# Four output buffers and one register load a unit in the last stage, output low terms bank by bank, routing counts by prefix sums

## The chip, the core and the metric

The kernel runs on one core of one Trainium2 chip. The time is that of one execution on the device, in microseconds (us). The core has five engines with instruction streams of their own: TensorE (PE in the profile, with its weight loads as PEld), VectorE (DVE), ScalarE (ACT), GpSimd (POOL) and SyncE (SP, which here only issues transfers). The engines wait for each other through semaphores that the kernel sets by hand.

## The reference, cut to what matters

The input `x` has 32 batches of 512 rows of 256 numbers. The first half is a pre-norm transformer block behind a plain layer norm, with a residual around the whole; the second picks one of eight 256 x 256 matrices for each position of the sequence.

```python
h0 = layernorm(x)
h = layer_norm(h0, ln1_w, ln1_b)                 # rows of 256
q, k, v = h @ Wq + bq, h @ Wk + bk, h @ Wv + bv  # 16 heads of 16
attn = softmax(q k^T / 4 + band(128))            # causal, window of 128
y = h0 + (attn v) @ Wo + bo
y = y + gelu(layer_norm(y, ln2_w, ln2_b) @ W1 + b1) @ W2 + b2
x = x + y
expert = argmax(position_code @ sign(tile_sigs).T)   # one of 8 for each of the 512 positions
out = x + layernorm(x) @ W[expert].T + b[expert]
```

The expert depends on the position alone, so its table is the same for all 32 batches.

## The kernel before, in words

The batches are pipelined by hand. `iteration(b, c, d, ahead)` exists once for each engine and interleaves the scores and the attention of batch b with the output projection and the feed-forward of batch c = b - 1 and the last products of batch d = b - 2. Batches 0, 1 and 31 are written out, batches 2 to 30 run in a hardware loop, and one more call without a b finishes batch 31. The order of each engine's work is the order of these calls; an engine that waits holds up all that is behind the wait.

Products that need more than one pass's precision are split: a factor is kept as a high part (`_h`) and a low part (`_l`), and high x high, high x low and low x high are summed. In the output projection (`project_out`, line 1405, through `split_product`, products on line 1329) ScalarE first rounds the transposed context to `cn_h` (line 691), VectorE then makes `cn_l` (line 991), and TensorE adds six products for each quarter of the rows, two of them with `cn_l`; the first `cn_l` product waits for `cTl_done`. Two calls fill two banks, each with two halves. VectorE adds each bank to the residual (`after_attention`, line 1048), takes the row statistics, GpSimd takes the power and norms four tiles (`norm2`, lines 531 and 536), and TensorE transposes them (`n2_transposes`, line 1441).

Batch 0 has no feed-forward beside it. There VectorE's row maxima (`head_max`, lines 1081 and 1088) alternate with TensorE's scores (line 1432): the scores of a head wait until the maxima of the head two before it are done. In between stand the biases folded through the weights (`output_bias`, `hidden_bias`, line 1286) and the routing: `route_scores` and `route_choice` find a one-hot of the expert for each position, `route_ranks` (lines 1302 and 1305, 14 products) counts how many earlier positions chose the same expert, and the steps behind it build the table that sorts the 512 positions by expert (`route_expert`, `route_slots`, `route_table`). A product of this number type is two instructions on TensorE, so `route_ranks` issues 28.

The finished rows of each batch go to a buffer in memory through indirect stores on GpSimd (`store`, line 597), already sorted by expert, four positions of all 32 batches to a group of 128 rows.

The last stage runs over 34 units of four such groups. For each unit: SP loads the rows (line 470, eight buffers); VectorE takes the statistics (`row_stats`, lines 1211 and 1215); ScalarE the root (`unit_sqrt`, line 796); VectorE scale and shift (`scale_shift`, lines 1225 and 1227); ScalarE norms four tiles (`unit_norm`, line 806); TensorE transposes them (`unit_transposes`, line 1336); ScalarE copies the result out (`unit_copy`, line 815); TensorE multiplies each group by its expert's matrix (`unit_products`, bias on line 1687, product on 1689), where the number of the expert is read into a register with one load for each group (line 1685); VectorE adds the residual half a unit at a time into one of two output buffers (`unit_out`, line 1238, behind a copy of the row numbers on line 1234); and GpSimd scatters the four groups with one indirect transfer each (`scatter`, line 665). VectorE's order for unit n is the statistics of unit n + 3, the output of unit n, scale and shift of unit n + 3; ScalarE's is copy n + 1, root n + 3, norm n + 2; TensorE's is transposes n + 1, products n. `unit_out` waits until the scatters of unit n - 2 have landed, because it writes their buffer again. `scatter` waits for both halves of the unit.

Of the kernel before, what the change touches and what calls it, by code (L numbers as in the profile page):

```python
# [28 lines left out]
P = 128  # L29
# [25 lines left out]
DEPTH = 8  # L55
NUNIT = -(-(-(-(L + NE * (SLOTS - 1)) // SLOTS)) // RUN)
# [44 lines left out]
def build(nc, x, Wq, bq, Wk, bk, Wv, bv, Wo, bo, W1, b1, W2, b2, ln1_w, ln1_b, ln2_w, ln2_b,  # L101
          sigs, We, be, consts, at, scratch, out):
    ctx = ExitStack()
    with ctx:
# [67 lines left out]
        scatter_rows = sb("scatter_rows", [P, 2, RUN], I32)  # L172
# [28 lines left out]
        b1_mm = sem("b1_mm")  # L201
        route_mm = sem("route_mm")
# [111 lines left out]
        p2_scatter = [sem(f"p2_scatter{i}") for i in range(2)]  # L314
# [27 lines left out]
        rows_out = [x_b2, x2]  # L342
# [23 lines left out]
        NFIRST, NLOAD = 12, 8  # L366
# [11 lines left out]
        def _(sp):  # L378
# [111 lines left out]
        def _(pool):  # L490
# [167 lines left out]
            def scatter(n, i):  # L658
# [3 lines left out]
                pool.wait_ge(p2_out, 2 * n + (P2_LEAD + 2))  # L662
                apart(pool, "Pool")
                for j in range(RUN):
                    nc.gpsimd.indirect_dma_start(
                        out, bass.IndirectOffsetOnAxis(ap=scatter_rows[:, i % 2, j:j + 1].bitcast(U32), axis=0),
                        rows_out[i % 2][:, j, :], None,
                        bounds_check=NB * L - 1, oob_is_err=False).then_inc(p2_scatter[i % 2], 16)
# [7 lines left out]
            for i in range(2):  # L676
                pool.wait_ge(p2_scatter[i], 16 * RUN * (NUNIT // 2))
# [3 lines left out]
        def _(act):  # L681
# [158 lines left out]
        def _(dve):  # L840
# [77 lines left out]
            def hidden_bias():  # L918
                dve.wait_ge(b1_mm, 2)
                link(nc.vector.tensor_tensor(b1_col[:, :], mix_bank[1][:, 0:NM], b1_col[:, :], ALU.add))  # L920

            def route_choice():
# [10 lines left out]
                nc.vector.tensor_tensor(r_onehot, r_cand, spread(r_small[:, 1, :]), ALU.is_equal).then_inc(route_dve, 1)  # L933
# [799 lines left out]
```

## Time and profile before

| what | value |
|---|---|
| time, median of 3 runs | 2343.55 us (2343.43 to 2343.89) |
| the profiled execution | 2342.44 us |
| its span, first to last instruction | 2340.7 us |
| TensorE busy | 2265.2 us, 97% of the span |
| VectorE busy | 1676.0 us, 72% |
| GpSimd busy | 1418.7 us, 61% |
| ScalarE busy | 1203.1 us, 51% |
| mean granted TensorE clock | 0.983 |
| chain that ended last | PE 83%, DVE 5%, issue 5%, ACT 3%, POOL 2% |

The span is divided into three stretches. The first 105 us are the start and batch 0. The loop and the written-out batches follow, up to about 2127 us, where the last store lands. The rest, some 213 us, is the last stage. Times of single rows count from the start of the span. "[0.25 <-POOL normed L536]" behind a row says that the engine stood idle for 0.25 us ahead of it and what ended that; "issue" there is time in which the engine waited for nothing that the profile shows. A row with "x4" is four instructions merged, and its duration runs from the first to the last of them.

### The profile page before, as it was taken

Reading aid. Unit: us, or ns where it says so; the run is one execution under the profiler, and the core shown is the slowest. Engines: PE = TensorE matmul, PEld = TensorE weight load, DVE = VectorE, ACT = ScalarE, POOL = GpSimd, SP = SyncE. Lnnn points to the kernel's source line nnn. Section 1 sums busy time; section 2 is a strip of 40 time slices with the busy share of each in tenths; the row PEclk is TensorE's granted clock in tenths of the full one; section 3 lists DMA queues with packets and bytes.
Section 4 is the critical chain, followed back from the end, with each engine's and each line's share of the span. In section 5 each row is a group of like instructions: output and inputs, shape, how many; then the busy total and the mean of one; then the engine's idle time right before and its main releaser. Section 6 shows DMA issues by size and latency. Waiting matters only on the chain.

```text
span 2340.7 us, 54857 instructions
## 1 busy us (share of the span) xinstructions
PE 2265.2 (97%) x15488; PEld 1829.7 (78%) x15489; DVE 1676.0 (72%) x4896; ACT 1203.1 (51%) x2204; POOL 1418.7 (61%) x2357
## 2 busy tenths in 40 slices
PE   7799999999999999999999999999999999997997
PEld 6577788887888878788887788878788887776775
DVE  5877777777777777777777777777777777744664
ACT  2455554545555555554545555555554545544654
POOL 3456665556665566665556665566665556652766
PEclk7899999999999999999999999999999999998999
DMA  6334455445444444455455534444455445433552
GB/s 171 56 79 98 93 106 109 103 106 109 106 88 96 95 95 95 93 107 109 103 106 109 106 88 96 95 95 95 93 106 109 103 106 109 97 70 129 191 186 96
DMA packets 153805, 246.03 MB, mean 105 GB/s; under 512 B 36258, under 2 KB 96034, under 8 KB 153762
## 3 DMA queue, kind: packets, MB, share of 16 engines
q1 hardware_dynamic: 141092, 211.96, 42.8%
q0 software_dynamic: 12672, 33.58, 4.1%
q8 instruction: 19, 0.31, 0.1%
q14 instruction: 22, 0.18, 0.0%
HBM read 58.76 MB, written 52.43 MB: 48 GB/s over the span
## 4 chain that ended last, share of the span: by engine, by line
PE 83%; DVE 5%; issue 5%; ACT 3%; POOL 2%; DMA 1%; SPq 1%; DVEq 0%; POOLq 0%; ACTq 0%
PE ffn_bank L1329 23%; PE ffn_bank L1481 17%; PE score_bank L1432 9%; PE score_bank L1498 8%; PE mix_bank L1517 8%; PE mix_bank L1329 4%; PE score_bank L1329 3%; PE score_bank L1362 2%; PE ffn_bank L1689 2%; ACT probs L736 1%; PE mix_bank L1441 1%; PE score_bank L1689 1%; DVE cn_l L991 1%; PE mix_bank L1388 1%; DVE nT_l L991 1%
## 5 line engine op out<-in xcount | busy, mean ns | idle before, releaser
L736 ACT ACTIVATE probs<-score_bank 128x512 f32<-128x512 f32 (+1 forms) x1024 | 480.1, 555 | 183.0 <-PE score_bank L1498 182.9
L612 POOL TENSOR_SCALAR_AFFINE_SELECT probs<-probs 128x256 f32<-128x256 f32 x1280 | 567.3, 485 | 10.3 <-ACT probs L736 10.1
L1481 PE MATMUL ffn_bank<-w,hidden 128*128 128x256 f32 x2048 | 501.3, 381 | 0.0
L1481 PEld LDWEIGHTS ffn_bank<-w,hidden 128*128 128x128 f32 x2048 | 365.4, 190 | 39.9
L1088 DVE TENSOR_REDUCE row_max<-score_bank 128x2 f32<-128x256 f32 x1024 | 381.9, 414 | 0.0
L1081 DVE COPY_PREDICATED score_bank<-wraps_half,score_bank 128x128 f32<-128x128 uint32 x1024 | 250.3, 290 | 141.8 <-PE score_bank L1432 135.7
L721 ACT ACTIVATE hidden<-ffn_bank,b_col 128x512 f32<-128x512 f32 x256 | 176.2, 688 | 324.5 <-PE ffn_bank L1329 324.5
L1025 DVE COPY_PREDICATED probs<-wraps,v_ones 128x256 f32<-128x256 uint32 x512 | 284.0, 619 | 80.0 <-ACT probs L736 79.6
L1432 PE MATMUL score_bank<-k_stack,q_pad 96*128 96x192 f32 (+2 forms) x2048 | 322.7, 288 | 13.7 <-DVE row_max L1088 10.4
L1432 PEld LDWEIGHTS score_bank<-k_stack,q_pad 96*128 96x128 f32 x2048 | 297.5, 196 | 45.0 <-DVE row_max L1088 8.5
L1498 PE MATMUL score_bank<-q_pad,k_stack 98*128 98x512 f32 (+1 forms) x1024 | 317.8, 411 | 0.7 <-ACT probs L736 0.5
L531 POOL TENSOR_TENSOR per_tile<-per_tile,minus_half 128x4 f32<-128x4 f32 x32 | 33.2, 1039 | 465.5 <-DVE per_tile L1065 465.5
L1498 PEld LDWEIGHTS score_bank<-q_pad,k_stack 98*128 98x128 f32 x1024 | 178.6, 189 | 76.4 <-ACT probs L736 46.9
L691 ACT ACTIVATE cn_h<-mix_bank 128x512 fp32r<-128x512 f32 x128 | 69.5, 595 | 324.2 <-PE mix_bank L1441 313.3
L1517 PE MATMUL mix_bank<-probs,v_ones 128*32 128x256 f32 (+1 forms) x4096 | 233.6, 357 | 1.9 <-POOL probs L612 1.9
L1517 PEld LDWEIGHTS mix_bank<-probs,v_ones 128*32 128x32 f32 x4096 | 113.5, 109 | 114.9 <-issue 41.8
L509 POOL TENSOR_TENSOR scale<-var,minus_half 128x8 f32<-128x8 f32 x32 | 53.6, 1675 | 242.9 <-DVE var L866 242.2
L1329 PE MATMUL ffn_bank<-cn_h,w_h 128*128 128x512 f32 x512 | 169.2, 411 | 0.2 <-ACT cn_h L691 0.2
L1329 PE MATMUL ffn_bank<-cn_h,w_l 128*128 128x512 f32 x512 | 161.6, 397 | 0.0
L1329 PE MATMUL ffn_bank<-cn_l,w_h 128*128 128x512 f32 x512 | 160.7, 395 | 0.0
L1108 DVE COPY ctxT<-mix_bank 128x512 f32<-128x512 f32 x128 | 87.5, 684 | 49.3 <-PE mix_bank L1517 49.2
L991 DVE TENSOR_TENSOR cn_l<-mix_bank,cn_h 128x512 fp32r<-128x512 f32 x128 | 82.4, 686 | 54.3 <-ACT cn_h L691 54.3
(200 smaller groups left out, 4010.2 us busy)
## 6 DMA issues: line engine op xcount, KB each, us to landing
q_pad<-q_h SPq DMA_DIRECT2D x512, 128.0 KB, 2.4
k_stack<-k_h SPq DMA_DIRECT2D x512, 64.0 KB, 2.0
q_pad<-q_l SPq DMA_DIRECT2D x256, 128.0 KB, 2.4
attended<-shape_constants SPq DMA_DIRECT2D x32, 544.0 KB, 10.1
x_in<-in_L_attn_x SPq DMA_DIRECT2D x32, 512.0 KB
k_stack<-k_l SPq DMA_DIRECT2D x256, 64.0 KB, 2.0
hidden<-attended SPq DMA_DIRECT2D x18, 512.0 KB, 4.0
ctxT<-attended SPq DMA_DIRECT2D x8, 512.0 KB, 4.1
```

The costliest lines, as they stand in the source:

```text
L612: done = nc.gpsimd.affine_select(out=block[:, s], in_=block[:, s], compare_op=ALU.is_ge, fill=0.0, base=0 if sign == 1 else WINDOW - P, pa ...
L721: nc.scalar.activation(hidden[:, m, :], ffn_bank[(m + 1) % 2][:, :], ACT.Gelu_apprx_tanh, bias=b1_col[:, m:m + 1]).then_inc(gelu_done, 1)
L736: nc.scalar.activation(probs[:, p % 4, 4 * P * kc:4 * P * kc + n], score_bank[kc][:, 0:n], ACT.Exp, scale=SCALE).then_inc(exp_done, 1)
L991: nc.vector.tensor_tensor(lo[:, k, :], banks[k][:, :], hi[:, k, :].bitcast(F32), ALU.subtract)\
L1025: last = nc.vector.copy_predicated(same, both(wraps[:, :]), both(zeros[:, :]))
L1081: nc.vector.copy_predicated(keys[:, :, 0:HALF], wraps_half[:, :].unsqueeze(1).broadcast_to([P, 2, HALF]), keys[:, :, P:P + HALF]).then_inc ...
L1088: last = nc.vector.tensor_reduce(row_max[:, p, i:i + 2], keys[:, :, 0:P], AX_X, ALU.max)
L1329: last = mm(out, lhsT, rhs, start=i == 0, stop=i == len(terms) - 1)
L1432: last = mm(bank[:, c0 + lo:c0 + P + HALF], q_pad[0:MAX_ROW, p, P * i:P * i + P], k_stack[0:MAX_ROW, p, HALF * (i - 2) + lo:HALF * (i + 1) ...
L1481: last = mm(bank[:, D * (t % 2):D * (t % 2) + D], hidden[:, m, P * t:P * t + P], w2[:, m, :], start=m == 0, stop=m == NM - 1)
L1498: mm(score_bank[kc][:, 0:2 * n], k_stack[0:MAX_ROW + 2, p, P * kc:P * kc + P], q_pad[0:MAX_ROW + 2, p, 2 * P * kc:2 * q1], start=True, sto ...
L1517: last = mm(mix_bank[g % 2][32 * j:32 * j + 32, P * kc:P * kc + n], v_ones[:, kc, VW * (4 * g + j):VW * (4 * g + j) + 32], cols[:, :, j % ...
```

## The change

In the last stage there are four output buffers in place of two (two new ones lie on the space of the raw expert biases), and `scatter` waits for each half of a unit by itself. TensorE reads the four expert numbers of a unit with one call ahead of its products. ScalarE's first calls come in another order. `bias_rows`, which writes on VectorE the expert biases that the products read, moves ahead of the last batch's outputs.

In the output projection the high products of both halves of a bank come first, then the low ones; only the first low one waits.

In the routing VectorE forms the running sums of the one-hots over the four tiles, so `route_ranks` needs three products in place of 14. `hidden_bias` is split: its first half stays, its second moves behind the second transposes of the maxima and into another bank, and VectorE adds it behind `route_table`. The expert comparisons are spread over the first four of the masks, two at a time, in place of one at each of seven. Two of SP's small loads (`ln2_w`, `ln2_b`) move behind the loads that the first weights wait for.

```diff
+NOUT = 4
...
-        rows_out = [x_b2, x2]
+        rows_out = [x_b2, x2] + [staged[:, HL + unit_cols * i:HL + unit_cols * (i + 1)].rearrange("p (j d) -> p j d", j=RUN)
+                                 for i in range(2)]
...
-        NFIRST, NLOAD = 12, 8
+        NFIRST, NLOAD = 10, 10
...
-            for i, v in enumerate((ln1_w, ln1_b, ln2_w, ln2_b)):
+            for i, v in enumerate((ln1_w, ln1_b)):
...
             sp.dma_start(cst, consts).then_inc(loaded, 16)
+            for i, v in enumerate((ln2_w, ln2_b)):
+                sp.dma_start(ln_col[:, 2 + i, :], col(v, KD), allow_slow_non_contiguous=True).then_inc(loaded, 16)
...
-                pool.wait_ge(p2_out, 2 * n + (P2_LEAD + 2))
-                apart(pool, "Pool")
                 for j in range(RUN):
+                    if j % 2 == 0:
+                        pool.wait_ge(p2_out, 2 * n + (P2_LEAD + 1 + j // 2))
+                        apart(pool, "Pool")
...
             unit_sqrt(0, 0)
+            unit_norm(0, 0)
             unit_sqrt(1, 1)
-            unit_norm(0, 0)
-            unit_sqrt(2, 2)
             unit_norm(1, 1)
             unit_copy(0, 0)
+            unit_sqrt(2, 2)
...
-                nc.vector.tensor_tensor(r_onehot, r_cand, spread(r_small[:, 1, :]), ALU.is_equal).then_inc(route_dve, 1)
+                link(nc.vector.tensor_tensor(r_onehot, r_cand, spread(r_small[:, 1, :]), ALU.is_equal))
+                nc.vector.memset(r_cand[:, 0, :], 0.0)
+                link(nc.vector.tensor_copy(r_cand[:, 1, :], r_onehot[:, 0, :]))
+                link(nc.vector.tensor_tensor(r_cand[:, 2, :], r_cand[:, 1, :], r_onehot[:, 1, :], ALU.add))
+                link(nc.vector.tensor_tensor(r_cand[:, 3, :], r_cand[:, 2, :], r_onehot[:, 2, :], ALU.add))
+                nc.vector.tensor_tensor(r_groups, r_cand[:, 3, :], r_onehot[:, 3, :], ALU.add).then_inc(route_dve, 1)
...
-                if isinstance(b, int) and b == 0 and p > 0:
-                    route_expert(p)
+                if isinstance(b, int) and b == 0 and 1 <= p <= NE // 2:
+                    for e in range(2 * p - 1, min(2 * p + 1, NE)):
+                        route_expert(e)
...
                 if b is None:
                     outputs(d, 1)
+                    bias_rows()
...
                     outputs(c, 1)
-                    bias_rows()
...
                         route_table()
+                        hidden_bias(1)
...
-                    dve.wait_ge(p2_scatter[i % 2], n0 * (16 * RUN // 2) + 16 * RUN * (i // 2))
+                    dve.wait_ge(p2_scatter[i % NOUT], n0 * (16 * RUN // NOUT) + 16 * RUN * (i // NOUT))
...
-                for c in range(NT):
-                    for c2 in range(c + 1):
-                        mm(ffn_bank[0][:, NE * c:NE * c + NE], const("before") if c2 == c else const("ones"),
-                           r_onehot[:, c2, :], start=c2 == 0, stop=c2 == c)
...
+                ranks = ffn_bank[0][:, 0:NE * NT]
+                mm(ranks, const("before"), r_onehot.rearrange("p c e -> p (c e)"), start=True, stop=False)
+                mm(ranks, const("ones"), r_cand.rearrange("p c e -> p (c e)"), start=False, stop=True)
+                mm(ffn_bank[0][:, NE * NT:NE * NT + NE], const("ones"), r_groups, start=True, stop=True).then_inc(route_mm, 1)
...
                 until(pe, cTh_done, c, KD)
+                for low in range(2):
+                    if low and u == 0:
+                        until(pe, cTl_done, c, KD)
+                    for r in range(2):
+                        rows = slice(P * (2 * u + r), P * (2 * u + r) + P)
+                        terms = [(cn_l[:, k, rows], wo_h[:, k, :]) for k in range(KD)] if low else \
+                            [(cn_h[:, k, rows], w[:, k, :]) for w in (wo_h, wo_l) for k in range(KD)]
...
-                    if c is None and m == 1:
-                        hidden_bias(1)
...
                     max_transposes(b, 1)
+                    if c is None:
+                        hidden_bias(1)
...
+                _, experts = nc.values_load_multi_w_load_instructions(
+                    unit_expert[0:1, bass.ds(n * RUN, RUN)], engines=[mybir.EngineType.PE], min_val=0, max_val=NE - 1)
                 pe.wait_ge(p2_copied, n * KD + KD)
...
-                    e = pe.value_load(unit_expert[0:1, bass.ds(n * RUN + j, 1)], min_val=0, max_val=NE - 1)
+                    e = experts[j]
```

## Rows read from the trace of the kernel before

**Rows 1.** Waits of the batch loop, 200 to 2050 us: total, times, longest.

```profile
PEld score_bank L1329 <- DVE cn_l L991: 8.5, 29, 0.3
```

**Rows 2.** One loop iteration in order of time: start, us, engine, line, operation [idle before].

```profile
1069.16 0.68 DVE L1048 TENSOR_TENSOR x<-score_bank,x 128x512 f32<-128x512 f32 x1
...
1074.04 2.16 POOL L536 TENSOR_SCALAR normed<-x,per_tile 128x256 f32<-128x256 f32 x4 [0.21 <-POOL per_tile L531]
...
1076.26 0.20 PEld L1441 LDWEIGHTS mix_bank<-ident,normed 128*128 128x128 f32 x2 [0.25 <-POOL normed L536]
```

**Rows 3.** Last stage: the scatters on GpSimd and VectorE's wait for them.

```profile
2150.48 0.97 POOL L665 DMA_INDIRECT out_rows<-x_b,scatter_rows  x1 [24.39 <-DVE x_b L1238]
...
2154.31 0.97 POOL L665 DMA_INDIRECT out_rows<-x_b,scatter_rows  x1 [0.30 <-issue]
...
2158.95 0.17 DVE L1234 COPY scatter_rows<-row_index 128x4 int32<-128x4 int32 x1 [2.62 <-DMA out_rows<-x_b,scatter_rows]
...
2161.37 0.97 POOL L665 DMA_INDIRECT out_rows<-x_b,scatter_rows  x1 [0.98 <-DVE x_b L1238]
...
2335.44 0.97 POOL L665 DMA_INDIRECT out_rows<-x,scatter_rows  x1 [0.30 <-issue]
```

**Rows 4.** Last stage, units 0 to 2: TensorE's weight loads and VectorE's outputs.

```profile
2148.91 0.69 DVE L1238 TENSOR_TENSOR x_b<-ffn_bank,hidden 128x512 f32<-128x512 f32 x1 [1.27 <-PE ffn_bank L1689]
...
2151.34 0.19 PEld L1687 LDWEIGHTS score_bank<-k_stack,all_ones 128*128 128x128 f32 x1
...
2152.32 0.19 PEld L1687 LDWEIGHTS score_bank<-k_stack,all_ones 128*128 128x128 f32 x1
...
2153.72 0.69 DVE L1238 TENSOR_TENSOR x<-score_bank,hidden 128x512 f32<-128x512 f32 x1 [1.26 <-PE score_bank L1689]
...
2153.88 0.86 PEld L1336 LDWEIGHTS mix_bank<-ident,x 128*128 128x128 f32 x8 [0.60 <-ACT x L806]
...
2154.98 0.19 PEld L1687 LDWEIGHTS ffn_bank<-k_stack,all_ones 128*128 128x128 f32 x1 [0.24 <-issue]
...
2156.10 0.19 PEld L1687 LDWEIGHTS ffn_bank<-k_stack,all_ones 128*128 128x128 f32 x1 [0.27 <-issue]
```

**Rows 5.** Line 1685, the register load: duration in ns, min/median/max.

```profile
L1685 PEldq TENSOR_LOAD <-unit_expert x136: 297/306/737, 2141.6 to 2327.0; - x136
```

**Rows 6.** Start of the kernel: a load's issue on SP, GpSimd's first norm.

```profile
6.96 0.43 SPq L388 DMA_DIRECT2D columns<-shape_constants  x1
...
8.73 4.29 POOL L522 TENSOR_SCALAR normed<-x_in,per_tile,scale 128x256 f32<-128x256 f32 x4 [0.23 <-POOL scale L509]
```

**Rows 7.** Batch 0, TensorE and VectorE.

```profile
44.44 3.46 PE L1286 MATMUL mix_bank<-ln_col,probs 128*128 128x1 f32 x16
...
48.70 4.32 PE L1302 MATMUL ffn_bank<-hidden 128*128 128x8 f32 x20
...
55.88 0.49 DVE L1081 COPY_PREDICATED score_bank<-wraps_half,score_bank 128x128 f32<-128x128 uint32 x2 [5.68 <-PE score_bank L1432]
```

**Rows 8.** Start of the last stage, VectorE and ScalarE.

```profile
2133.75 0.16 DVE L1227 SCALAR_TENSOR_TENSOR row_max<-mv,row_max 128x4 f32<-128x4 f32 x1
...
2135.79 2.06 ACT L806 ACTIVATE normed<-hidden,row_max 128x256 f32<-128x256 f32 x4
...
2140.14 1.05 ACT L815 ACTIVATE w<-mix_bank 128x512 f32<-128x512 f32 x2
```

**Rows 9.** The last batch: VectorE's first residual sum, the last two stores, VectorE beside them.

```profile
2085.39 0.69 DVE L1048 TENSOR_TENSOR x<-score_bank,x 128x512 f32<-128x512 f32 x1 [1.40 <-PE score_bank L1329]
...
2121.52 1.52 POOL L597 DMA_INDIRECT attended<-y,y_rows  x1 [4.63 <-DVE y L1103]
...
2122.96 2.28 DVE L1119 TENSOR_TENSOR k_stack<-probs,k_stack 1x2048 fp32r<-1x2048 f32 x1
...
2123.35 2.74 POOL L597 DMA_INDIRECT attended<-y,y_rows  x1 [0.30 <-issue]
```

**Rows 10.** Line 597, the last batch's stores, from issue to landing.

```profile
DMA to landing us min/median/max: 2.4/2.5/4.2
```

More of the change, by code:

```diff
@@ L201, in build @@
         b1_mm = sem("b1_mm")
+        b1_done = sem("b1_done")
         route_mm = sem("route_mm")
@@ L313, in build @@
         P2_LEAD = 4
-        p2_scatter = [sem(f"p2_scatter{i}") for i in range(2)]
+        p2_scatter = [sem(f"p2_scatter{i}") for i in range(NOUT)]
         HL = NE * KD * D
@@ L675, in _ @@
                 scatter(NUNIT - TAIL + i, i)
-            for i in range(2):
-                pool.wait_ge(p2_scatter[i], 16 * RUN * (NUNIT // 2))
+            for i in range(NOUT):
+                pool.wait_ge(p2_scatter[i], 16 * RUN * len(range(i, NUNIT, NOUT)))
         @block.scalar
@@ L1230, in unit_out @@
             def unit_out(n, i, n0):
-                if not (isinstance(n, int) and n < 2):
-                    dve.wait_ge(p2_scatter[i % 2], n0 * (16 * RUN // 2) + 16 * RUN * (i // 2))
-                nc.vector.tensor_copy(scatter_rows[:, i % 2, :], row_index[:, bass.ds(n * RUN, RUN)])\
+                if not (isinstance(n, int) and n < NOUT):
+                    dve.wait_ge(p2_scatter[i % NOUT], n0 * (16 * RUN // NOUT) + 16 * RUN * (i // NOUT))
+                nc.vector.tensor_copy(scatter_rows[:, i % NOUT, :], row_index[:, bass.ds(n * RUN, RUN)])\
                     .then_inc(p2_scatter_rows, 1)
@@ L1285, in hidden_bias @@
                     for k in range(KD):
-                        last = mm(mix_bank[1][:, m:m + 1], w1_raw[:, k, P * m:P * m + P], ln_col[:, 3, k:k + 1],
+                        last = mm((mix_bank, ffn_bank)[part][1][:, m:m + 1], w1_raw[:, k, P * m:P * m + P], ln_col[:, 3, k:k + 1],
                                   start=k == 0, stop=k == KD - 1)
@@ L1299, in route_ranks @@
                 pe.wait_ge(route_dve, 1)
-                for c in range(NT):
-                    for c2 in range(c + 1):
-                        mm(ffn_bank[0][:, NE * c:NE * c + NE], const("before") if c2 == c else const("ones"),
-                           r_onehot[:, c2, :], start=c2 == 0, stop=c2 == c)
-                for c in range(NT):
-                    last = mm(ffn_bank[0][:, NE * NT:NE * NT + NE], const("ones"), r_onehot[:, c, :], start=c == 0,
-                              stop=c == NT - 1)
-                last.then_inc(route_mm, 1)
+                ranks = ffn_bank[0][:, 0:NE * NT]
+                mm(ranks, const("before"), r_onehot.rearrange("p c e -> p (c e)"), start=True, stop=False)
+                mm(ranks, const("ones"), r_cand.rearrange("p c e -> p (c e)"), start=False, stop=True)
+                mm(ffn_bank[0][:, NE * NT:NE * NT + NE], const("ones"), r_groups, start=True, stop=True).then_inc(route_mm, 1)
             def route_rows():
@@ L1406, in project_out @@
                 until(pe, cTh_done, c, KD)
-                for s in range(2):
-                    cols = slice(P * (2 * u + s), P * (2 * u + s) + P)
-                    last = split_product(score_bank[2 + u][:, D * s:D * s + D], [
-                        (cn_h[:, k, cols], cn_l[:, k, cols], wo_h[:, k, :], wo_l[:, k, :]) for k in range(KD)],
-                        rows=True, low=lambda: until(pe, cTl_done, c, KD))
+                for low in range(2):
[5 more added lines that the diff above has]
+                            [(cn_h[:, k, rows], w[:, k, :]) for w in (wo_h, wo_l) for k in range(KD)]
+                        for i, (lhsT, rhs) in enumerate(terms):
+                            last = mm(score_bank[2 + u][:, D * r:D * r + D], lhsT, rhs,
+                                      start=not low and i == 0 and r == 0, stop=bool(low) and i == KD - 1 and r == 1,
+                                      skip_group_check=True)
                 last.then_inc(attn_ready, 1)
```

23 lines of the change are left out of this document (14 added, 9 removed).

## The prediction

> **What bounds the kernel now.** I read the busy shares first (TensorE, PE, hardly ever rests, so only what lies on its path can pay), then the waits of the batch loop, then one loop iteration in order of time, and last the same view of the last stage, the start, batch 0 and the last batch.
>
> In the loop, PE's weight loads wait 0.3 us an iteration for `cn_l`, the low part of the context that VectorE makes, in the output projection [rows 1]. A second wait, for GpSimd's `normed`, follows 8.5 us later. Between the two stands a chain that does not need PE: VectorE's residual sum starts with no wait ahead of it, and four GpSimd operations deliver their last tile at 1074.04 + 2.16 = 1076.20, just when PE loads it, after 0.25 of idle time [rows 2].
>
> The last stage runs 34 units, and four loops of about equal length close there.
> - Buffers: the unit that reuses an output buffer issues its first scatter 2161.37 - 2150.48 = 10.89 us after the unit two before it; in between VectorE waits 2.62 for the fourth scatter to land [rows 3]. That is 5.45 a unit.
> - Norm: from the last output of a unit (2148.91) to the transposes whose norm stood behind it (2153.88) 4.97 us, the last 0.60 with PE idle. From there 1.10 to the first product (0.24 of it idle on issue), three products 1.12 apart now, and 1.40 from the last one to its output (2152.32 to 2153.72) [rows 4]. Together 10.83 for two units, 5.41 a unit.
> - PE's own order: 4 x 1.12 and about 0.9 for the transposes, 5.4. Between two products stand the register load, 0.306 us in the median [rows 5], and its address and check.
> - GpSimd: (2154.31 - 2150.48) / 3 = 1.277 us a scatter [rows 3], 5.11 a unit.
>
> From the end of unit 0's last output, 2148.91 + 0.69 = 2149.60, to the end of the span, 2340.7, are 191.1 us. The last scatter is issued at 2335.44 [rows 3], so 5.26 of them follow it.
>
> **The change part by part.** The sum is made against the profiled execution, 2342.44 us. The median of the runs shown is 1.1 us above it, and I carry the difference over to that median.
>
> *Start.* Two of SP's loads move behind the last that the first weights wait for. An issue is 0.43 us [rows 6] and a short gap, so VectorE's weight split may start up to 1.0 earlier. The path is GpSimd's first norm, which takes 4.29 [rows 6] where the same four operations take 2.16 in the loop [rows 2]; the split runs beside it. Less overlap gives back 0.2 to 1.0. I take **0.5**, since the step ahead of the norm would now meet the split.
>
> *Batch 0.* PE loses 16 bias instructions, 3.46 us, and 22 of 28 in the ranks: 20 take 4.32 [rows 7], so 22 take 4.75. VectorE gets five small operations of 0.16 (such a price is in [rows 8]) to 0.2, about 1.0, in a stretch where it later waits 5.68 for PE [rows 7]. That wait is what goes; next late is VectorE's own row of maxima, so I credit 5.7 and not PE's 8.2. The bias instructions come back between two groups of transposed scores, where ScalarE's exponentials are the path and give them some cover: I charge 0.5, and 2.2 if little of it holds. One more expert comparison ahead of the next batch's input is charged 0.4. Sum **4.8**, ends 2.5 and 6.0.
>
> *Output projection, bank by bank.* Four more high products stand ahead of the wait for `cn_l`, so its 0.3 us go in each of 31 iterations: 9 us, if PE were the path there. But VectorE's sum did not wait for PE, GpSimd's tile still comes at 1076.20, and PE, 0.3 early, waits 0.55 there in place of 0.25 [rows 2]. **0** in the loop, ends 0 and 9. Only in the last batch does VectorE wait for the projection, 1.40 us [rows 9], and there four of eight products go ahead of the wait: **0.3**.
>
> *Bias rows earlier.* VectorE's three bias operations move from the end of the last batch to before its final sums. At the old place they are hidden from PE, but not from GpSimd: the two last stores took 1.52 and 2.74 to issue beside them [rows 9], where an issue takes 0.97 [rows 3]. Undisturbed the second starts at 2121.52 + 0.97 + 0.30 = 2122.79 and lands 2.5 later, at 2125.3; it landed 4.2 after its start [rows 10], at 2127.55. SP's loads, and with them the stage, wait for that. **2.2**, ends 0.5 (only the first is freed) and 2.3. At the new place the last batch's feed-forward covers them; without that cover they would cost their own 5 us.
>
> *ScalarE's order.* Norm 0 no longer waits for the second root: it starts behind 2133.75 + 0.16, at about 2133.95 and not at 2135.79. Then norm 0 (2.06), root 1 and its scale (0.7), norm 1 (2.06) and copy 0 (1.05) end at 2139.85, where copy 0 ended at 2140.14 + 1.05 = 2141.19 [rows 8]. PE's second transposes wait for it: **1.3**, ends 0.5 and 1.9.
>
> *Last stage.* Four buffers make the buffer loop 10.9 us for four units, so it binds no more. GpSimd may start on half a unit; its extra wait and increment should hide in the 0.30 between scatters, as the pairs between units do. One load of four registers replaces four: products come 0.98 apart (2151.34 to 2152.32 [rows 4]) and PE's own order falls to about 4.9. Next late is the norm loop: 4.97 + 1.15 + 2.94 + 1.40 = 10.46, plus what the load takes above 0.306. No row shows a load of four: at least 0.3 (one trip), at most 4 x 0.306 = 1.2 [rows 5]. I take 0.5, near the single load, as most of that looks like one trip. That is 5.33 a unit. 33 units, 0.4 less for each of the last three, which hold up no norm, are 174.7; then 0.88 from an output to its scatter (2149.60 to 2150.48), 1.28 and 5.26 are 182.1, and 0.5 for stalls of GpSimd, which has 0.2 of slack a unit: 182.6, **8.5** less than 191.1. Ends: GpSimd's floor, 135 x 1.277 + 5.26 from a start 1.1 ahead of 2149.60, 176.6 (gain 14.5); and a load of 1.2, 5.68 a unit, 193.7 (loss 2.6).
>
> The trace shows 0.306 us for one register. The Trainium skill ("Runtime: NRT & Kernel Launch", section "Instruction fetch mechanics") states about 200 ns per register, in bulk too. By that rule four would take an estimated 0.8 us, a unit 5.48 and the kernel about 2331; no run here shows it yet.
>
> Sum: 0.5 + 4.8 + 0 + 0.3 + 2.2 + 1.3 + 8.5 = 17.6, so 2324.8 against the profiled execution and **2325.9** against the median.
>
> **The rivals.**
> - *Registers are paid one by one*, at the row's 0.306: 1.2 in front of each unit, 5.68 a unit, and the stage loses 2.6. The other 9.1 leave 6.5: 2337. For it: the load stands behind PE's wait, so nothing hides it. Against: much of a single load may be latency. Chance 0.14. The rule from the Trainium skill's page "Runtime: NRT & Kernel Launch", above, is a milder form of this rival.
> - *The projection's wait was real*: GpSimd's chain moves with PE, and 9 us more come back: 2317. For it: 0.3 of idle PE in every iteration [rows 1]. Against: [rows 2]. Chance 0.09.
> - *Batch 0 gives nothing*, because the bias products land on ScalarE's path and delay the next batch's input: 2331. Chance 0.08.
> - *Slower*: the one load expands into four with their own address, load and check, in front of the products. Unhidden one is about 0.75 (0.306 and as much again around it), four are 3.0, 2.25 more than today's first. Two units take 12.7, one 6.36, the stage about 25 more; less the 9.1 that is 2359. It decides from 1.3 us of added exposure a unit on (5.88 a unit), where the stage loses what the rest brings. Against: the change asks for one call. Chance 0.03.
> - *The buffers do nothing*, as VectorE's wait for landed scatters stays: then the load does little either, and the first rival's price holds; it is in that chance.
>
> **How the numbers follow.** Forecast 0.64, rivals 0.14, 0.09, 0.08 and 0.03, and 0.02 for no effect at all. The range takes in the forecast's ends, batch 0 without gain and the projection's full gain, and ends short of registers one by one: 2316 to 2335. A measurement of this kernel can tell about 0.2%, 4.7 us, from no change; all cases but the last two are faster by more. Faster 0.94, same 0.03, slower 0.03.
>
> **What would show it.** Right: the wait for `cn_l` gone, the one for `normed` about 0.3 longer and the loop's period as it was; VectorE's waits for landed scatters gone; units 5.3 apart, with transposes still waiting for ScalarE; the last two stores issued in 0.97; the wait of 5.68 in batch 0 gone. Wrong: a loop period shorter by 0.3; a load of 0.8 or more; or units 5.11 apart with GpSimd never idle, where the load is free and the stage gains over 12.

## The result, and the profile after

| | before | after |
|---|---|---|
| time, median | 2343.72 us (12 runs) | 2337.85 us (12 runs) |
| the profiled execution, its span | 2342.44, 2340.7 us | 2338.04, 2336.1 us |
| mean granted TensorE clock | 0.983 | 0.983 |

The ratio is 0.9973, 95% interval 0.9964 to 0.9981: faster by 5.9 us (0.3%), where 17.6 were forecast and the range ended at 2335. The two spans differ by 4.6 us, and five points in order of time show where the steps stand.

| point in the trace | before | after | ahead by |
|---|---|---|---|
| GpSimd's second norm of a loop iteration [rows 2] | 1074.04 | 1070.76 | 3.28 |
| VectorE's residual sum of the last batch [rows 9] | 2085.39 | 2081.47 | 3.92 |
| SyncE's first load of the last stage | 2127.56 | 2121.32 | 6.24 |
| unit 0's last output [rows 4] | 2148.91 | 2141.87 | 7.04 |
| end of the span | 2340.7 | 2336.1 | 4.6 |

Up to the first output of the last stage the change is 7.0 us ahead. Then it loses 2.4: from the end of that output to the end of the span it takes 193.5 us, before 191.1, forecast 182.6.

**The loop.** Waits of the loop from 200 to 2050 us (total, times, longest), before and after:

```profile
PEld mix_bank L1441 <- POOL normed L536: 8.0, 30, 0.3
...
PEld mix_bank L1462 <- POOL normed L542: 18.2, 58, 0.3
```

The wait for `cn_l`, 8.5 us [rows 1], is gone. The wait for GpSimd's normed rows has grown from 8.0 us to 18.2, so it takes up all of that and 1.7 us more. The loop itself gains nothing: the kernel is 2.83 us ahead in its first iteration, 3.28 in the second and 3.13 in the last.

**The bias rows.** After, the last two stores on GpSimd and the first load of the last stage on SyncE:

```profile
2117.60 0.98 POOL L603 DMA_INDIRECT attended<-y,y_rows  x1 [4.64 <-DVE y L1119]
2118.88 0.97 POOL L603 DMA_INDIRECT attended<-y,y_rows  x1 [0.30 <-issue]
...
2121.32 2.04 SPq L476 DMA_DIRECT2D hidden<-attended  x4
```

The issues of 1.52 and 2.74 [rows 9] are 0.98 and 0.97, as forecast.

**Batch 0.** After, VectorE's row maxima and the statistics of the next input:

```profile
50.26 0.49 DVE L1097 COPY_PREDICATED score_bank<-wraps_half,score_bank 128x128 f32<-128x128 uint32 x2 [0.98 <-PE score_bank L1453]
...
58.23 0.43 DVE L860 BATCH_NORM_STATS2 stats<-x_in 128x6 f32<-128x256 f32 x1 [2.01 <-DMA x_in<-in_L_attn_x]
```

The wait of 5.68 [rows 7] is 0.98 now, and the step is 5.62 us ahead (50.26 against 55.88). Then VectorE waits 2.01 for the next batch's input, which nothing brought forward.

**The last stage.** After, TensorE's weight loads at two unit borders, one early in the stage and one past its middle (start, us, what, in brackets the idle time ahead):

```profile
2158.01 0.86 PEld L1349 LDWEIGHTS mix_bank<-ident,x 128*128 128x128 f32 x8 [0.36 <-ACT x L813]
2160.03 0.19 PEld L1710 LDWEIGHTS ffn_bank<-k_stack,all_ones 128*128 128x128 f32 x1 [1.17 <-issue]
...
2253.71 1.01 PEld L1349 LDWEIGHTS mix_bank<-ident,normed 128*128 128x128 f32 x8
2255.40 0.19 PEld L1710 LDWEIGHTS score_bank<-k_stack,all_ones 128*128 128x128 f32 x1 [0.68 <-issue]
2255.54 0.73 PEld L1712 LDWEIGHTS score_bank<-probs,w 128*128 128x128 f32 x4
2256.29 0.19 PEld L1710 LDWEIGHTS score_bank<-k_stack,all_ones 128*128 128x128 f32 x1
```

From the transposes to the first product pass 2.02 and 1.69 us, where it was 1.10 [rows 4] (in the median of the units 1.79, before 1.07); 1.17 and 0.68 of it TensorE stands idle on "issue". The next product follows 0.89 later, with no idle time. What fills the gap is on the sequencer. After, line 1701 (the load's call) between 2253.3 and 2255.2 (count, duration in ns as min/median/max, first and last start):

```profile
L1701 PEldq FUSED_REGOPS  x5: 46/146/151, 2253.4 to 2254.8; - x5
L1701 PEldq SEQ_ASSERT  x4: 18/18/18, 2254.2 to 2255.0; - x4
L1701 PEldq TENSOR_LOAD <-unit_expert x1: 334/334/334, 2253.5 to 2253.5; - x1
```

The load itself takes 0.334 us. But behind it each of the four registers gets an operation of 0.15 and an assertion that its value is one of 0 to 7, about 0.27 us apiece, so the call lasts from 2253.4 to 2255.0, 1.6 us. It could not start earlier, because it stands behind the transposes' wait for the next unit's norm, and that norm's last tile ends at 2252.79 + 0.59 = 2253.38. After, ScalarE there:

```profile
2252.79 0.59 ACT L813 ACTIVATE normed<-x_in,row_max 128x256 f32<-128x256 f32 x1
```

VectorE's waits for landed scatters are gone. GpSimd waits longer for VectorE's outputs in their place: 22.9 us without the wait for the first unit, 10.5 before. Units are 5.58 us apart on average from first scatter to first scatter, 5.49 before.

### The profile page after: what moved, and what is told of

The parts are those of the page before. It is cut to its first block and busy times, and to the rows that moved or that the text cites. A ratio compares the mean times of both kernels' runs of the same rounds, so it can differ in the third digit from the quotient of the medians.

```text
span 2336.1 us, 54684 instructions
## 1 busy us (share of the span) xinstructions
PE 2246.5 (96%) x15466; PEld 1828.2 (78%) x15467; DVE 1683.2 (72%) x4902; ACT 1203.6 (52%) x2204; POOL 1419.3 (61%) x2357
## 5 line engine op out<-in xcount | busy, mean ns | idle before, releaser
L1040 DVE COPY_PREDICATED probs<-wraps,v_ones 128x256 f32<-128x256 uint32 x512 | 289.0, 629 | 74.5 <-ACT probs L743 74.2
```

What stands on the lines that cost most here:

```text
L1040: last = nc.vector.copy_predicated(same, both(wraps[:, :]), both(zeros[:, :]))
```

## The experiments

Each kernel was timed in five rounds beside the kernel before. "Stage" is the time from the end of unit 0's last output to the end of the span, as above, from one profile each; kernels with the same last stage agree in it within 0.6 us (193.5 in the changed kernel, 193.8 in e8, 193.2 in e12).

### What holds the last stage

**e1: one load a product again.**

```diff
-                _, experts = nc.values_load_multi_w_load_instructions(...)
-                    e = experts[j]
+                    e = pe.value_load(unit_expert[0:1, bass.ds(n * RUN + j, 1)], min_val=0, max_val=NE - 1)
```

> The changed kernel with the four register loads back in front of their products (one a product), all else as changed. Theory A (the one load's whole call, 1.6 us of TensorE's sequencer, stands uncovered between a unit's transposes and its first product, and this ate what four buffers gave): the units go from 5.6 us apart to about 5.4 (the sequencer's own 1.15 a product and 0.8 for the transposes), the idle time on issue ahead of the first product falls from 0.7 to 1.2 us to under 0.3, the stage is some 6 us shorter, about 2331 us. Rival B (the stage is held by something the buffers or the half-unit scatters brought, such as GpSimd or the DMA rings): the stage stays at 193.5 us and the kernel at 2338. Rival C (single loads are just as dear in a stage without the buffer loop): 2338 too, but with the idle time now ahead of every product.

2332.25 us, ratio 0.9948 (0.9935 to 0.9962); stage 190.4. Theory A's direction, at half its size in the stage (3.1 us shorter than 193.5 where 6 were expected). e1, weight loads of one unit:

```profile
2251.20 1.01 PEld L1349 LDWEIGHTS mix_bank<-ident,normed 128*128 128x128 f32 x8
2252.19 0.19 PEld L1708 LDWEIGHTS score_bank<-k_stack,all_ones 128*128 128x128 f32 x1
...
2253.31 0.19 PEld L1708 LDWEIGHTS score_bank<-k_stack,all_ones 128*128 128x128 f32 x1 [0.27 <-issue]
```

The first product comes 0.99 behind the transposes, and 0.27 of idle time stands ahead of each of the others. That idle time is what rival C named as its sign, so it holds in part. The single loads are better than the one load at its place. And four buffers with single loads are worth 191.1 - 190.4 = 0.7 us, hardly more than that spread: units are 5.49 us apart on average in e1 as in the kernel before, so TensorE's own order was a loop of the same length.

**e2: two buffers in place of four** (`NOUT = 2`).

> The changed kernel with two output buffers in place of four, the scatters still released by half units, the one register load kept. Theory A: TensorE's unit of 5.6 us is longer than the buffer loop of 5.45, so buffers bind nothing here: 2338 us, within 1.5 us of the changed kernel, with VectorE's waits for landed scatters back at a small size. Rival B (the buffers bring or cost something by themselves): over 3 us off in either direction; if the two loops add up, units of 5.8 and about 2344.

2336.31 us, 0.9966 (0.9954 to 0.9978); stage 192.1. The interval overlaps the changed kernel's: two of the four buffers bring nothing there. Theory A.

**e3: no load** (`e = (RUN * i + j) % NE`: each product takes a fixed expert, so the kernel leaves out the choice by the routing).

> The changed kernel with no register load at all in the last stage: each product takes a fixed expert, so the choice of the expert by the routing is left out of the computation, and the number of products and their sizes stay. Theory A: the idle time ahead of the first product goes, units fall to the next bound, which is the norm loop at about 5.2 us (10.41 for two units) or GpSimd's 5.11: the stage is 13 to 16 us shorter than 193.5, about 2323 us. Rival B (stage held by GpSimd or the transfers at 5.6): 2338. If TensorE alone were left, 4.95 a unit and 2316.

2320.92 us, 0.9902 (0.9887 to 0.9917); stage 178.0. Without the load the stage is 15.5 us shorter, more than the 10.9 that it lost against the forecast.

**e4: two loads of two registers**, the first ahead of the next unit's transposes, the second between the second and the third product.

```diff
+                    experts = unit_experts(n0 + i, 0, RUN // 2)
                     unit_transposes(n0 + (i + 1), i + 1)
...
+                    if j == RUN // 2:
+                        experts = unit_experts(n, j, RUN // 2)
+                    e = experts[j % (RUN // 2)]
```

> The changed kernel with its load of four registers cut into two of two: the first ahead of the next unit's transposes (behind the products that are queued already), the second between the second and the third product. Theory A: a call costs 0.5 us and 0.27 us a register on the sequencer, so two calls take 1.04 us each, where the work queued ahead covers about 1 us; the idle time ahead of the first product goes, units come to 5.2 to 5.3 us (norm loop), the stage is 10 to 13 us shorter than the 193.5 of the changed kernel: 2325 to 2328 us. Rival (a call costs what it costs wherever it stands, because the queue ahead covers little): two calls expose about 1 us each, units 5.8 or more, 2344.

2321.19 us, 0.9900 (0.9885 to 0.9915); stage 178.0, the same as with no load at all; the time is some 4 us under the expected 2325 to 2328.

**e5: the one load of four, ahead of the transposes.**

```diff
+                    experts = unit_experts(n0 + i, 0, RUN)
                     unit_transposes(n0 + (i + 1), i + 1)
-                    unit_products(n0 + i, i)
+                    unit_products(n0 + i, i, experts)
```

> The changed kernel with its one load of four registers moved as a whole ahead of the next unit's transposes, where it runs behind the products already queued and beside TensorE's wait for the norm. Theory A (the call takes 1.6 us of the sequencer and is covered by what is queued ahead of it, about 1.3 us at this place): what stays open is 0.3 to 0.7 us, and it no longer adds to the wait for the norm; units of 5.3 to 5.5 us, about 2330 us, between the changed kernel and the load cut in two. Rival (only the place matters, not the size): as good as two by two, 2321. Rival (only the size matters): 2338, as changed.

2319.88 us, 0.9897 (0.9882 to 0.9912); stage 177.9. My theory gave it 1.3 us of cover and was wrong; the rival "only the place matters" holds. e5, line 1700 (the call) between 2252.3 and 2254.2, and the weight loads around it:

```profile
L1700 PEldq FUSED_REGOPS  x4: 146/148/151, 2252.8 to 2253.7; - x4
L1700 PEldq SEQ_ASSERT  x4: 18/18/18, 2253.0 to 2253.9; - x4
L1700 PEldq TENSOR_LOAD <-unit_expert x1: 331/331/331, 2252.4 to 2252.4; - x1
```

```profile
2251.86 0.19 PEld L1712 LDWEIGHTS score_bank<-k_stack,all_ones 128*128 128x128 f32 x1
...
2255.00 0.85 PEld L1349 LDWEIGHTS mix_bank<-ident,x 128*128 128x128 f32 x8 [0.21 <-ACT x L813]
2255.82 0.19 PEld L1712 LDWEIGHTS ffn_bank<-k_stack,all_ones 128*128 128x128 f32 x1
```

The call is as long as it was, 1.6 us. But it starts at 2252.4, while the weights of the second of four products are loaded: the sequencer has passed all the products by then, the last of which loads its weights from 2253.83 on. It is over 1.0 us before the transposes start, and the first product follows them by 0.82. In the changed kernel the same call could not start before the norm had ended.

**e9: the load at its changed place, without the test of each value.**

```diff
-                    ..., min_val=0, max_val=NE - 1)
+                    ..., min_val=0, max_val=NE - 1, skip_runtime_bounds_check_because="...")
```

> The changed kernel with its one load of four registers at its place in front of the products, but without the check of each value against 0 and 7 (the operations on each register after the load that take 0.27 us apiece). Theory A (what is dear in the call is 0.27 us a register of checking, and 0.5 us is the load itself): the call takes 0.5 to 0.7 us in place of 1.6, the first product comes about 1.1 to 1.3 us after the transposes in place of 2.0, and the prediction's norm loop with its load of 0.5 us holds: units of 5.2 to 5.35, the kernel at 2322 to 2327 us. Rival B (each register costs its time without a check too, because the value is moved or scaled): the call stays above 1.3 us and the kernel at 2335 to 2338.

2320.78 us, 0.9904 (0.9889 to 0.9919); stage 178.5. e9, line 1701 in two units:

```profile
L1701 PEldq FUSED_REGOPS  x2: 46/46/46, 2252.2 to 2257.1; - x2
L1701 PEldq TENSOR_LOAD <-unit_expert x2: 333/416/498, 2252.3 to 2257.3; - x2
```

A call is two instructions now, the address and the load. So of the 1.6 us some 1.1 are the tests, and either to hide the call (e4, e5) or to empty it (e9) brings the stage to 178.

**What binds then.** e5, GpSimd's scatters of one unit:

```profile
2251.47 0.97 POOL L672 DMA_INDIRECT out_rows<-probs,scatter_rows  x1 [0.30 <-issue]
2252.74 0.97 POOL L672 DMA_INDIRECT out_rows<-probs,scatter_rows  x1 [0.30 <-issue]
2254.02 0.97 POOL L672 DMA_INDIRECT out_rows<-probs,scatter_rows  x1 [0.31 <-DVE probs L1255]
2255.30 0.97 POOL L672 DMA_INDIRECT out_rows<-probs,scatter_rows  x1 [0.30 <-issue]
```

They follow each other at 1.277 us with no gap, 5.11 a unit: the floor that the prediction named as the end of its gain (176.6).

### What the buffers are worth

**e6: e4's loads with two buffers.**

> The load cut in two by two and two output buffers in place of four. GpSimd now sets the unit with four scatters at 1.277 us, 5.11 us. Theory A (the half-unit release alone shortens the loop of two buffers by the second output's 0.7 us and more, to about 10.0 us for two units): two buffers are nearly enough, 2321 to 2323 us, with short waits for landed scatters. Rival B (the loop of two buffers is still the 10.89 us of the kernel before): units of 5.45, the stage 11 us longer, 2332.

2318.78 us, 0.9899 (0.9884 to 0.9914); stage 176.7. Theory A: with scatters released by half units two buffers are enough. The 1.3 us between it and e4 lie behind the last scatter: from its issue to the end of the span pass 5.2 to 5.3 us in the four profiles with two buffers (before, e2, e6, e10) and 6.5 to 6.6 in the twelve with four. At its end GpSimd waits once for each buffer; that these waits are the cause is not shown.

**e11: e5's load, four buffers, scatters released by whole units** (the wait of the kernel before).

> The load ahead of the transposes and four buffers, with scatters released by whole units as in the kernel before. Theory A (either the half-unit release or more buffers breaks the loop of 10.89 us; with four buffers it has 10.89 us for four units): GpSimd's 5.11 us a unit stay the bound, and only the first scatter comes about 1.5 to 2 us later: 2321 to 2322.5 us. Rival B (the half-unit release is what pays, buffers don't): units of 5.45, about 2330.

2321.90 us, 0.9911 (0.9896 to 0.9926); stage 179.9. Theory A: four buffers are enough without half units. The 2.0 us more than e5's stage are the first scatter, which starts 0.88 behind the end of unit 0's last output and not 1.09 ahead of it.

**e10: the kernel before, with the load of four ahead of the transposes and nothing else.**

> The kernel before with one edit alone: its four loads become one load of four registers ahead of the next unit's transposes; two buffers and scatters released by whole units stay. Theory A (the buffer loop of 10.89 us for two units closes over landing, VectorE and GpSimd and has no TensorE in it): the units stay at 5.45 us, VectorE's waits for landed scatters grow, the kernel gains at most 3 us: 2341 to 2344 us. Rival B (TensorE alone held the stage, the buffers bind nothing): units of 5.1 to 5.2, 12 us less, about 2331.

2336.83 us, 0.9973 (0.9962 to 0.9983); stage 185.2, 5.9 less than the 191.1 of the kernel before. It lies between the two expectations. VectorE's waits in the last stage, of the kernel before and of e10:

```profile
DVE scatter_rows L1234 <- DMA out_rows<-x_b,scatter_rows: 14.6, 8, 2.6
DVE scatter_rows L1234 <- DMA out_rows<-x,scatter_rows: 13.0, 9, 2.7
...
DVE scatter_rows L1234 <- DMA out_rows<-x_b,scatter_rows: 35.6, 14, 3.7
DVE scatter_rows L1234 <- DMA out_rows<-x,scatter_rows: 19.0, 8, 3.8
```

The waits for landed scatters doubled, from 27.6 us to 54.6, so the buffers do bind, as theory A has it. But their loop is not fixed at the 10.89 us for two units that theory A reckoned with: the first scatters of one buffer at 2258.14 and 2268.87 are 10.73 apart, and on average a unit takes 5.31 us in e10 and 5.49 in the kernel before. I had allowed 3 us for that, and it was 33 x 0.18 = 5.9. So each part alone brings less than both: buffers 0.7 (e1), load 5.9 (e10), and together about 13 (177.9 in e5). Of the four buffers and the half units one is enough.

### The steps ahead of the last stage

**e8: the output projection in its old order.**

> The changed kernel with the output projection in its old order, tile by tile with the low part in between. Theory A (in the loop the wait for the context's low part only stood ahead of a wait for GpSimd's normed rows that ends at the same time): the loop's period stays 63.85 us, the wait for the low part is back at 0.3 us in 30 places and the one for the normed rows 0.3 shorter; only the last batch loses 0.3 to 0.4 us: 2338.2 us. Rival B (the reordering is worth its 0.3 us in each of 30 iterations): 2346 to 2347.

2337.86 us, 0.9976 (0.9966 to 0.9987). Theory A. e8, waits of the loop, 200 to 2050 us:

```profile
PEld score_bank L1342 <- DVE cn_l L1006: 8.4, 29, 0.3
PEld mix_bank L1455 <- POOL normed L542: 8.1, 29, 0.3
```

Both waits are back as in the kernel before and the time is the changed kernel's. The last batch loses the 0.36 us that it had gained (VectorE's wait 1.41 for 1.04).

**e12: the bias rows back at their old place.**

> The changed kernel with VectorE's three bias operations back behind the last batch's final sums. Theory A (beside them GpSimd's issue of the last two stores takes 1.52 and 2.74 us in place of 0.98 and 0.97): the stores are dear again, SyncE's loads of the last stage start 2.2 to 2.4 us later behind the last sum, and the kernel is 2.3 us longer, 2340.1 us against 2337.9. Rival B (the stage's start is set by something else): no change.

2339.33 us, 0.9984 (0.9975 to 0.9993). e12, the last two stores:

```profile
2117.80 1.52 POOL L603 DMA_INDIRECT attended<-y,y_rows  x1 [4.63 <-DVE y L1119]
2119.63 2.73 POOL L603 DMA_INDIRECT attended<-y,y_rows  x1 [0.30 <-issue]
```

The dear issues are back to the hundredth, and SyncE's loads start at 2123.82, 2.50 later. Unit 0's last output is 1.71 later and the median 1.5, so part of the 2.3 is made up on the way. The mechanism is shown, up to the stage's start; what it is worth in the kernel's time is not, as the two intervals overlap.

**e7: e4's loads, with the next batch's input issued two head pairs earlier in batch 0.**

```diff
-                    if p == NPAIR - 1 and ahead:
+                    if p == (NPAIR - 3 if isinstance(b, int) and b == 0 else NPAIR - 1) and ahead:
```

> The load cut in two by two, and in batch 0 the load of the next batch's input issued two head pairs earlier on SyncE (12 issues of 0.6 us, 7 us). Theory A (batch 0 gave 3.7 us and not 4.8 because VectorE's statistics then waited 2.0 us for that input, which is issued behind SyncE's long row of copies): the wait of 2.0 us goes and about 1.8 us come back: 2319.4 us against 2321.2 without it; the two head pairs behind it are stacked 0.6 us later and hold nobody up. Rival B (ScalarE or the row maxima are the path there, the wait is beside it): no change, 2321. Rival C (the copies of the last two head pairs are late in place of the input): 2321 to 2322.

2320.40 us, 0.9898 (0.9883 to 0.9914), as e4. The wait for the input is gone and VectorE's statistics end 1.3 us earlier; but by 141 us that lead is gone, and at the second norm of the loop e7 is 3.6 us ahead of the kernel before, e4 3.7. So the wait was real, and to remove it alone brings nothing that shows. Behind it TensorE's granted clock differed between the kernels, which led to the next pair.

**e13: the second half of the bias products back among the scores** (e5 otherwise), **e14: e5 again, beside it.**

```diff
+                    if c is None and m == 1:
+                        hidden_bias(1)
...
                     max_transposes(b, 1)
-                    if c is None:
-                        hidden_bias(1)
```

> The kernel with the load ahead of the transposes, and the second half of the bias products back at its old place among batch 0's scores, still into its own bank. Theory A (the 16 one-column products between the transposed scores bring TensorE's clock down to 1.2 GHz there, and the half speed of the 6 us behind them eats 1 to 2 us of batch 0's gain): the clock stays at 1.0 from its rise on, and the first second-norm of batch 1 comes 1 to 2 us earlier against the same kernel with them: 2318 to 2319 us against 2320. Rival B (the clock falls for what lies ahead of it, the gaps in the scores that the shorter rank count left): the clock is at 0.5 between 74 and 78 us all the same, and the time is the same within 0.5 us. Rival C (at the old place they cost TensorE their 1.7 to 3.5 us again): 2321 to 2323.

> The kernel with the load ahead of the transposes and all else as changed, on the chip of e13 and as its control: 2320 us, with the clock at 0.5 somewhere between 74 and 78 us in batch 0.

2318.95 us, 0.9891 (0.9874 to 0.9907), and 2320.64 us, 0.9894 (0.9877 to 0.9910). The times don't tell them apart. The profiles do. Changed kernel, TensorE in stretches of 2 us (stretch, length, busy and instructions, granted clock, DMA share, GB/s):

```profile
72.00:74.00 2.00, 2.00 (x19) 1.00 0.00 0
74.00:76.00 2.00, 1.98 (x7) 0.60 0.07 16
76.00:78.00 2.00, 2.00 (x9) 0.50 0.76 86
78.00:80.00 2.00, 2.00 (x18) 0.50 1.02 59
```

and e13:

```profile
72.00:74.00 2.00, 1.69 (x6) 0.88 0.03 8
74.00:76.00 2.00, 2.00 (x13) 1.00 0.34 47
76.00:78.00 2.00, 2.00 (x24) 1.00 1.01 74
78.00:80.00 2.00, 1.73 (x21) 1.00 1.01 75
```

With the 16 one-column products at 71.88, TensorE then works at 1.2 GHz in the changed kernel: the first four transposes of the input take 1.05 there and 0.60 in e13. In e13 the clock stays at 1.00 from its rise to 86 us, theory A's sign. From 76 to 78 us it is 0.97 to 1.00 in the three profiles without the products at that place (before, e10, e13) and 0.50 to 0.70 in the thirteen with them; in ten of these it had risen ahead of the products, in three (e2, e7, e12) it had not. The first second norm behind batch 0 starts at 114.85 in the kernel before, 112.83 in the changed one, 112.10 in e14 and 109.28 in e13. At the old place the products cost nothing that shows: they take 3.46 us there at the lower level, but TensorE would stand idle for 2.29 of it (changed kernel, row maxima), and the next scores start at 46.95 as against 46.84. That the slow stretch goes with their place is shown, by one profile of e13 against the others; how much of the time it is worth is not, as e14 and e5, the same kernel, differ by 1.3 us at that point. e4 to e7, e9 and e13 are all about 1% faster than the kernel before, and more than 15 us faster than the changed one; among them the intervals overlap.

## Why the prediction was wrong, step by step

**The last stage, 8.5 forecast, a loss of 2.4.** This is the step that failed, and in one term above all: "I take 0.5, near the single load, as most of that looks like one trip". The loop that binds was the right one, the norm loop plus what the load takes more than before. The text put TensorE's own order down as "the register load, 0.306 us in the median, and its address and check", and then let only the load instruction grow, by 0.2. What grew was the call. One load with its address and test takes 0.75 us in the kernel before. Before, line 1685 between 2254.2 and 2255.1:

```profile
L1685 PEldq FUSED_REGOPS  x2: 46/98/151, 2254.3 to 2254.8; - x2
L1685 PEldq TENSOR_LOAD <-unit_expert x1: 302/302/302, 2254.5 to 2254.5; - x1
L1685 PEldq SEQ_ASSERT  x1: 18/18/18, 2255.0 to 2255.0; - x1
```

The load of four takes 1.6 (after, line 1701). The term is therefore 0.85 and not 0.19, for two units, and two units take 11.19 us from first scatter to first scatter, in the median, where the sum has 10.65.

By the term alone 33 x (0.85 - 0.19) / 2 = 10.9 us, and 182.6 + 10.9 = 193.5 is what the stage measured; that this fits to the tenth is luck. After, the last unit's last output and the last scatter:

```profile
2324.60 0.69 DVE L1255 TENSOR_TENSOR x<-score_bank,hidden 128x512 f32<-128x512 f32 x1 [1.27 <-PE score_bank L1712]
...
2329.52 0.97 POOL L672 DMA_INDIRECT out_rows<-x,scatter_rows  x1 [0.31 <-issue]
```

From unit 0's last output, 2141.87, to the last unit's pass 182.7 us, where the sum has 174.7. So 8.0 of the 10.9 lie in the units. From there to the issue of the last scatter pass 4.2, where the sum has 0.88 + 1.28, and 6.58 follow it where the sum has 5.26 (the end with four buffers, see e6); the 0.5 for stalls of GpSimd is not seen apart.

The sum was also too long for the load that it assumed. e9's call is about as short as that, 0.4 to 0.6 us, and its stage takes 178.5 and not 182.6. There the way from the transposes to the first product takes 0.89 in the median, where the sum has 1.15 (its rows say 1.10, with an idle 0.24 in it) and 0.19 for the load, and GpSimd binds, with units 5.13 apart.

The first rival gave nearly this time (2337), by another mechanism: four times 0.306. That is not what happens. In the trace the load of four takes 0.336 in the median and the load of one 0.306 [rows 5], about 0.01 us a register; the 0.27 apiece is the test. After, all loads of line 1701:

```profile
L1701 PEldq TENSOR_LOAD <-unit_expert x34: 329/336/549, 2133.7 to 2317.2; - x34
```

The Trainium skill ("Runtime: NRT & Kernel Launch", section "Instruction fetch mechanics") states about 200 ns for each register, in bulk too, and has the register loads in mind that the runtime puts around a kernel. This load, whose values lie on the chip, does not follow that, and the measurement decides. The slower rival saw that address and check count ("about 0.75"), but took the call to expand into four.

With the load out of the way GpSimd's 5.11 a unit binds. The prediction kept that as its far end, 176.6; e6 measured 176.7, and e5, with the longer end of four buffers, 177.9.

**Batch 0, 4.8 forecast, and the start, 0.5.** Together they gave 3.3 in the profiled run, and 3.2 to 5.2 in the eleven others with the same batch 0. The start gave nothing: GpSimd's first norm still takes 4.30, and TensorE's first products wait for the last small load until 8.83 (8.78 before). In batch 0 the credit of 5.7 for VectorE's wait was right (5.62 there). The term that likely missed is the charge for the moved bias products: 0.5, with 2.2 as the end if the cover failed. They take 1.84 us of their own, and the products behind them run at half the clock, which the prediction did not think of. In e13, with them at the old place, the lead in the loop is 5.4 us, about the 5.3 forecast for the two steps. That is one run, ahead of the best of the twelve others by 0.2, and the kernel before varies as well (e10, with the same batch 0, has the point 0.6 later), so the size is not shown. "Next late is VectorE's own row of maxima" was wrong in the place, the next batch's input was, but e7 shows that this cost nothing.

**Output projection, 0 in the loop and 0.3 in the last batch.** Right, with the forecast signs (e8): the wait moved over to `normed`, the last batch's wait went from 1.40 to 1.04. The last two batches together gave 0.8; 0.4 of it, in the batch before the last, is there in e8 too, so it isn't the projection's, and its cause stays open.

**Bias rows, 2.2.** 6.24 - 3.92 = 2.3 up to the loads; by e12 1.7 of it are left at unit 0's last output.

**ScalarE's order, 1.3.** 0.8 in the changed kernel. From SyncE's first load to unit 0's last output it takes 21.35 us before and 20.55 after. With the load ahead of the transposes it takes 18.69 to 20.12 (e5, e11, e13, e14), so part of the gain may have been hidden behind the call in front of the first unit's products; as e5 and e14, the same kernel, differ by 1.2 here, that is not shown. No run undid this step alone.

Of the listed signs the waits for landed scatters, the stores and the wait in batch 0 came as listed; the units are 5.58 us apart and not 5.3. Of the listed signs against, "a load of 0.8 or more" was the one to look for, and would have been missed by who looks at the load's row alone, 0.336.

## What to carry to other kernels

Price a register load by the whole call on the engine's sequencer, from its first register operation to its last assertion, and not by the load's row; and put it ahead of the semaphore wait in front of which it isn't needed, since a sequencer that isn't held by a wait runs ahead of the array (in e5 the call was done 1.0 us before the next transposes). Where two loops have the same length, try the edits together as well as alone: here the buffers brought 0.7 us, the load ahead 5.9, both 13. And where tiny products are moved in between full ones, look at the granted clock behind them: here the full ones from 76 to 78 us had 0.50 to 0.70.

## What was not expected of the hardware

- The range test of a loaded value costs about 0.27 us a register on TensorE's sequencer (0.15 for the operation, the rest the assertion and gaps), the load itself 0.31 for one register and 0.34 for four.
- With sixteen one-column bias instructions ahead of them, the products of 74 to 80 us ran at 1.2 GHz in the changed kernel, though TensorE stayed busy (1.98 to 2.00 of each 2 us).
- Twelve kernels with the same batch 0 had, at 240 us, a lead of 3.2 to 5.2 us over the kernel before, one profile each, and carried it to the middle of the loop within 0.3 us. Steps of a microsecond in batch 0 are not told apart by one profile each.
